# A fifth input buffer, the first layer's normalised input in another buffer, and a new order of the steps, in a four-layer graph network

**Trace summary.** The page is one execution under the profiler, slowest core; times in us unless marked ns, Lnnn a source line. Parts: engine busy times, 40 slices in busy tenths (PEclk is TensorE's granted clock), DMA queues, the critical chain, the costliest instruction groups (busy, mean ns, idle before and its releaser), DMA issues.

```text
span 1863.9 us, 39145 instructions
## 1 busy us (share of the span) xinstructions
PE 1775.7 (95%) x13188; PEld 1659.8 (89%) x13188; DVE 1702.8 (91%) x4800; ACT 1543.2 (83%) x3656; POOL 1045.1 (56%) x1425
## 2 busy tenths in 40 slices
PE   4889999999999999999999999999999999999984
PEld 3779999999999999999999998999999999999874
DVE  5789999999999999999999999999999999999873
ACT  4669888889888889988888988888988888988765
POOL 3335556665556665555666555666555665555545
PEclk9899999999999999999999999999999999999998
DMA  5000211211121211221120121121121111022000
GB/s 198 12 12 13 58 55 49 58 32 38 58 58 47 58 46 24 57 58 52 52 57 15 55 58 55 49 58 28 42 58 57 46 58 47 24 58 58 18 18 23
DMA packets 123141, 89.30 MB, mean 48 GB/s; under 512 B 71360, under 2 KB 106176, under 8 KB 122944
## 3 DMA queue, kind: packets, MB, share of 16 engines
q1 hardware_dynamic: 122944, 86.79, 16.4%
HBM read 53.22 MB, written 16.78 MB: 38 GB/s over the span
## 4 chain that ended last, share of the span: by engine, by line
ACT 31%; DVE 28%; PE 25%; POOL 6%; issue 5%; DMA 5%; SPq 0%; POOLq 0%; DVEq 0%; ACTq 0%
ACT prob L380 8%; DVE prob L480 7%; PE ps L549 7%; PE ps L551 6%; PE ps L550 6%; ACT prob L376 5%; DVE ht_lo L490 3%; ACT edge L373 2%; DMA out<-xs 2%; DVE prob L534 2%; ACT th L390 2%; DMA xs<-x 2%; ACT tp L390 2%; DVE prob L529 2%; POOL rstd L317 2%
## 5 line engine op out<-in xcount | busy, mean ns | idle before, releaser
L321 POOL TENSOR_TENSOR ht_lo<-h,ht_hi 128x256 fp32r<-128x256 f32 x384 | 343.9, 905 | 547.2 <-ACT ht_hi L363 543.2
L551 PE MATMUL ps<-ht_hi,pl 128*128 128x256 f32 x1536 | 433.3, 282 | 0.0
L380 ACT ACTIVATE prob<-prob,neg_max 128x512 f32<-128x512 f32 x384 | 285.0, 742 | 19.6 <-DVE neg_max L502 19.5
L502 DVE CUSTOM_DVE_ANT_0 prob<-prob,pen 128x512 f32<-128x512 f32 x384 | 276.7, 727 | 16.5 <-ACT prob L376 14.9
L551 PEld LDWEIGHTS ps<-ht_hi,pl 128*128 128x128 f32 x1536 | 291.5, 190 | 0.0
L376 ACT ACTIVATE prob<-ps,h 128x512 f32<-128x512 f32 x384 | 259.7, 695 | 3.4 <-PE ps L609 2.3
L480 DVE TENSOR_SCALAR prob<-xs,mean_var,rstd 128x256 f32<-128x256 f32 x512 | 252.6, 534 | 6.2 <-POOL rstd L317 4.0
L549 PE MATMUL ps<-wg_hi,ht_hi 128*128 128x258 f32 x768 | 232.2, 302 | 12.0 <-DVE ht_lo L490 10.7
L356 ACT ACTIVATE ht_hi<-ps 128x512 fp32r<-128x512 f32 x320 | 191.0, 597 | 38.5 <-PE ps L585 36.6
L585 PE MATMUL ps<-ident,prob 128*128 128x128 f32 x1280 | 191.1, 276 | 30.8 <-DVE prob L480 26.0
L550 PE MATMUL ps<-wg_lo,ht_hi 128*128 128x258 f32 x768 | 218.6, 285 | 0.0
(11 more groups left out here) (87 smaller groups left out, 5513.6 us busy)
## 6 DMA issues: line engine op xcount, KB each, us to landing
prob<-adj SPq DMA_DIRECT2D x32, 1024.0 KB, 5.2
xs<-x SPq DMA_DIRECT2D x32, 512.0 KB, 3.7
out<-xs SPq DMA_DIRECT2D x32, 512.0 KB, 3.9
pen<-pen SPq DMA_TRANSPOSE x128, 2.5
tprob<-L_gnn_a SPq DMA_DIRECT2D x2, 256.0 KB, 7.7
prob<-L_gnn_w_root SPq DMA_DIRECT2D x2, 256.0 KB, 8.1
prob<-L_gnn_w_rel SPq DMA_DIRECT2D x2, 256.0 KB, 7.4
tprob<-L_gnn_W SPq DMA_DIRECT2D x1, 256.0 KB, 4.0
```

Source lines behind the costliest of these rows:

```text
L321: pool.tensor_tensor(ht_lo[s][:, t, :], h[s][:, t, 0:D], ht_hi[s][:, t, 0:D].bitcast(F32), ALU.subtract).then_inc(whl_ready[s], 1)
L380: act.activation(prob[s][:, t, :], prob[s][:, t, :], ACT.Exp, scale=-1.0, bias=neg_max[s][:, t:t + 1], accum_out=row_sum[s][:, t:t + 1])\
L502: dve.tensor_tensor_reduce(prob[s][:, t, :], prob[s][:, t, :], penalties[s][:, t, :], -1.0, -LOWEST, ALU.add, ALU.min, neg_max[s][:, t:t + ...
L551: mm = pe.matmul(acc, ll, rh, start=False, stop=(j == len(pairs) - 1))
```

**Starting point.**

- median of 3 runs: 1866.94 us (1865.06 to 1868.03)
- the profiled execution: 1865.69 us, span 1863.9 us
- TensorE matmul (PE) busy: 1775.7 us, 95%
- VectorE (DVE) busy: 1702.8 us, 91%
- ScalarE (ACT) busy: 1543.2 us, 83%
- GpSimd (POOL) busy: 1045.1 us, 56%
- DMA, mean: 48 GB/s

**Computes.**

```python
# layer 0 (layer 1 alike, with W transposed, no relu at the end)
h = max(layernorm(x), 0);  Wh = h @ W
e = leaky_relu((Wh @ a1)[:, :, None] + (Wh @ a2)[:, None, :], 0.2)
x = x + relu(softmax(where(adj > 0, e, -big), axis=2) @ Wh)
# layer 2: two convolutions, each y = elu(h @ Wroot + b + (mask^T @ h / deg) @ Wrel), mask = (adj == 1)
h = max(layernorm(x), 0);  x = x + conv(conv(h))
# layer 3: as layer 0, softmax over axis=1, elu in the place of relu
x = x + elu(softmax(where(adj > 0, e, -big), axis=1) @ Wh)
```

**Change tried.**

`x` has five buffers for four slots: batch `b` uses `xs[b % 5]`, and its load waits for the store of batch `b - 5`, not of batch `b - 4`. The first layer's normalised input goes to the buffer `h`, which later holds that layer's values, and no longer to `prob`. So `nm` of layer 0 waits, from the second turn on, for the last low part of the values of the slot's batch before, and not for its own masks; the wait for the masks goes to the first `pr`, which overwrites the adjacency. All plans and the `STARTS` (62 us apart in both) are new. The scratch of the preparation and W3 are kept elsewhere, and batch 3's `x` is loaded without waiting for W3.

```diff
+INPUTS = 5
-    14.548:mk:0:0 15.441:mk:1:0 18.336:mk:2:0 18.478:st:0:0 18.479:av:0:0 18.480:st:0:1 20.265:av:0:1
-    22.131:nm:0:0 23.370:nm:0:1 25.004:lo:0:0 25.392:lo:0:1 31.903:qq:0:0 37.623:qq:0:1 43.116:pl:0:0
+    23.047:st:0:0 27.830:av:0:0 28.377:st:0:1 33.078:av:0:1 42.811:nm:0:0 44.583:nm:0:1 45.120:lo:0:0
+    47.244:lo:0:1 47.414:mk:0:0 53.333:mk:1:0 55.880:mk:2:0 70.844:qq:0:0 74.020:qq:0:1 76.271:iv:0:0
...
-DVE_PREPARE = [(23.38, 'g0', 0), (25.70, 'g1', 0), (33.46, 'g3', 0)]
+DVE_PREPARE = [(43.98, 'g0', 0), (47.04, 'g1', 0), (68.95, 'g3', 0)]
...
 SP_PLAN = """
-    0.000:la:0:0 18.478:lx:0:0 107.698:td:3:0 263.627:ou:3:0
+    0.000:lx:0:0 46.337:la:0:0 190.473:td:3:0 299.203:ou:3:0
 """
...
-        xs = slots("xs", [P, T, D])
+        xs = [sb(f"xs_{i}", [P, T, D]) for i in range(INPUTS)]
...
+        def xb(s, n):
+            return xs[(SLOTS * n + s) % INPUTS]
+
+        def first_normal(s, t):
+            return h[s][:, t, 0:D]
...
-        w3_raw = xs[3][:, 0:2, :]
+        w3_raw = xs[4][:, 0:2, :]
...
-        scratch = h[2][:, 0, 0:D]
+        scratch = pen1[3][:, 0, :].bitcast(F32)
...
             load_adj(2, 0)
+            load_x(3, 0)
             sp.wait_ge(w3_ready, 2)
-            load_x(3, 0)
...
                 elif what == "lx" and n:
-                    sp.wait_ge(out_stored[s], DMA * n)
+                    last_use = SLOTS * n + s - INPUTS
+                    if last_use < 0:
+                        sp.wait_ge(w3_ready, 2)
+                    else:
+                        sp.wait_ge(out_stored[last_use % SLOTS], DMA * (last_use // SLOTS + 1))
                     load_x(s, n)
...
                 elif what == "pr":
                     act.wait_ge(other_ps[s], 3 * n + g + 1)
+                    if i == 0 and t == 0:
+                        act.wait_ge(masks_ready[s], 3 * n + 3)
...
                 elif what == "nm":
-                    if i == 0:
-                        dve.wait_ge(masks_ready[s], 3 * n + 3)
+                    if i == 0 and n:
+                        dve.wait_ge(whl_ready[s], 12 * n)
+                    elif i == 0 and s == 3:
+                        dve.wait_ge(w1_turned, 1)
...
-                        nm = dve.tensor_scalar(normal(s, q), xs[s][:, q, :], mean_var[s][:, q, 0:1], rstd[s][:, q:q + 1],
+                        nm = dve.tensor_scalar((normal if i else first_normal)(s, q), xb(s, n)[:, q, :], mean_var[s][:, q, 0:1], rstd[s][:, q:q + 1],
                                                ALU.subtract, ALU.mult)
```

More of the change, by code:

```diff
@@ L19 @@
 GAT_OF_LAYER = {0: 0, 1: 1, 3: 2}
[L24 to L29, removed]
@@ L30 @@
-DVE_PREPARE = [(23.38, 'g0', 0), (25.70, 'g1', 0), (33.46, 'g3', 0)]
-POOL_PREPARE = [(36.50, 'lo3', 0), (44.93, 'cl', 0), (44.95, 'cl', 1), (44.97, 'cl', 2), (44.99, 'cl', 3)]
-PE_PLAN = """
[L33 to L41, removed]
+STARTS = [0.000, 61.837, 123.674, 185.511, 247.348, 309.185, 371.022, 432.859, 494.696, 556.533, 618.370,
+          680.207, 742.044, 803.881, 865.718, 927.555, 989.392, 1051.229, 1113.066, 1174.903, 1236.740,
+          1298.577, 1360.414, 1422.251, 1484.088, 1545.925, 1607.762, 1669.599, 1731.436, 1793.273,
+          1855.110, 1916.947]
@@ new lines @@
+PE_PREPARE = [(44.00, 'w1t', 0)]
+ACT_PREPARE = [(42.22, 'hi0', 0), (46.33, 'hi1', 0), (65.23, 'hi3', 0), (69.34, 'ch', 0), (69.36, 'ch', 1), (69.38, 'ch', 2), (69.40, 'ch', 3)]
+DVE_PREPARE = [(43.98, 'g0', 0), (47.04, 'g1', 0), (68.95, 'g3', 0)]
+POOL_PREPARE = [(69.33, 'lo3', 0), (73.45, 'cl', 0), (73.47, 'cl', 1), (73.49, 'cl', 2), (73.51, 'cl', 3)]
+PE_PLAN = """
+    42.811:tn:0:0 44.583:tn:0:1 46.273:vl:0:0 51.988:vl:0:1 53.570:vl:0:2 55.986:vl:0:3 62.443:ot:0:0
+    73.270:tr:0:0 78.182:tr:0:1 81.820:pd:0:0 86.695:tr:0:2 86.809:pd:0:1 87.897:tr:0:3 88.307:pd:0:2
+    93.828:pd:0:3 98.245:tn:1:0 100.734:vl:1:0 102.062:tn:1:1 103.683:vl:1:1 104.391:vl:1:2 105.339:vl:1:3
+    107.980:ot:1:0 117.230:tr:1:0 125.734:tr:1:1 127.299:pd:1:0 128.663:tr:1:2 129.840:pd:1:1 132.933:tr:1:3
+    133.912:pd:1:2 138.923:pd:1:3 144.975:tn:2:0 151.069:tn:2:1 154.107:wc:0:0 157.837:wc:0:1 160.405:wc:0:2
+    161.651:wc:0:3 164.227:ag:0:0 166.151:ag:0:1 168.072:ag:0:2 170.034:ag:0:3 172.073:tn:3:0 179.791:wc:1:0
+    180.225:tn:3:1 189.844:wc:1:1 192.965:wc:1:2 200.102:wc:1:3 205.833:ag:1:0 208.063:ag:1:1 210.661:ag:1:2
+    214.027:ag:1:3 227.230:tn:4:0 228.522:tn:4:1 231.664:vl:3:0 233.690:vl:3:1 234.129:vl:3:2 238.665:vl:3:3
+    240.913:ot:3:0 282.329:pd:3:0 284.977:pd:3:1 285.839:pd:3:2 287.621:pd:3:3
@@ L42 @@
 """
 ACT_PLAN = """
[L44 to L58, removed]
+    43.875:hi:0:0 46.880:hi:0:1 48.304:cp:0:0 50.580:wh:0:0 53.066:cp:0:1 54.712:wh:0:1 55.464:cp:0:2
@@ new lines @@
+    57.209:cp:0:3 65.693:pr:0:0 71.595:pr:0:1 71.617:ex:0:0 71.890:wh:0:2 71.954:pr:0:2 72.211:wh:0:3
+    75.643:tp:0:0 75.695:ex:0:1 77.846:pr:0:3 79.548:tp:0:1 82.361:ex:0:2 84.144:ro:0:0 87.005:tp:0:2
+    87.896:ex:0:3 88.307:ro:0:1 89.955:tp:0:3 92.445:ro:0:2 96.311:ro:0:3 99.219:hi:1:0 102.462:hi:1:1
+    103.683:cp:1:0 103.684:cp:1:1 103.879:wh:1:0 103.880:wh:1:1 104.849:cp:1:2 107.009:cp:1:3 108.180:wh:1:2
+    109.182:pr:1:0 109.444:wh:1:3 109.770:pr:1:1 110.150:pr:1:2 110.225:ex:1:0 117.362:tp:1:0 120.590:ex:1:1
@@ new lines @@
+    120.644:pr:1:3 123.104:ex:1:2 125.734:tp:1:1 129.682:ex:1:3 129.992:tp:1:2 133.730:tp:1:3 149.634:hi:2:0
+    154.396:hi:2:1 156.336:yh:0:0 160.271:yh:0:1 162.239:yh:0:2 163.274:yh:0:3 168.621:cn:0:0 169.651:ce:0:0
+    173.005:hi:3:0 174.474:cn:0:1 178.483:ce:0:1 183.478:yh:1:0 184.674:hi:3:1 193.668:yh:1:1 196.858:yh:1:2
+    201.807:yh:1:3 215.807:cn:1:0 218.167:ce:1:0 219.489:cn:1:1 219.490:ce:1:1 227.240:hi:4:0 230.333:hi:4:1
+    233.824:cp:3:0 234.368:cp:3:1 236.251:cp:3:2 238.665:cp:3:3 241.264:pr:3:0 249.772:pr:3:1 249.880:ex:3:0
@@ L59 @@
+    253.930:pr:3:2 256.206:hp:3:0 262.115:ex:3:1 263.704:sc:3:0 264.448:hp:3:1 269.297:ex:3:2 269.813:wh:3:0
+    270.665:pr:3:3 271.626:hp:3:2 273.907:sc:3:1 273.908:wh:3:1 274.230:ex:3:3 274.459:sc:3:2 275.171:hp:3:3
+    279.328:wh:3:2 279.329:sc:3:3 279.330:wh:3:3 283.128:on:3:0 283.366:ox:3:0 286.087:on:3:1 286.088:ox:3:1
+    287.801:on:3:2 287.808:ox:3:2 288.081:on:3:3 289.007:ox:3:3
 """
 DVE_PLAN = """
-    14.548:mk:0:0 15.441:mk:1:0 18.336:mk:2:0 18.478:st:0:0 18.479:av:0:0 18.480:st:0:1 20.265:av:0:1
@@ new lines @@
+    77.526:pl:0:0 79.500:qq:0:2 81.904:pl:0:1 82.677:qq:0:3 84.136:iv:0:1 87.005:pl:0:2 88.885:iv:0:2
+    91.535:iv:0:3 92.800:pl:0:3 93.612:st:1:0 93.819:av:1:0 95.116:nm:1:0 98.197:st:1:1 99.340:av:1:1
+    99.671:lo:1:0 100.671:nm:1:1 103.683:lo:1:1 109.233:qq:1:0 110.129:qq:1:1 116.174:qq:1:2 117.362:pl:1:0
+    123.325:qq:1:3 126.223:iv:1:0 127.661:pl:1:1 128.166:xo:1:0 128.648:iv:1:1 132.932:pl:1:2 133.330:iv:1:2
+    133.639:xo:1:1 136.229:st:2:0 136.273:pl:1:3 136.295:xo:1:2 136.470:av:2:0 138.381:iv:1:3 142.350:xo:1:3
@@ new lines @@
+    143.738:nm:2:0 144.048:st:2:1 145.094:av:2:1 150.665:nm:2:1 151.519:lo:2:0 155.937:lo:2:1 156.852:yl:0:0
+    160.485:yl:0:1 162.239:yl:0:2 163.437:yl:0:3 166.296:dg:0:0 166.801:uu:0:0 166.980:dg:0:1 168.621:uu:0:1
+    170.143:dg:0:2 170.693:cx:0:0 170.754:uu:0:2 171.717:dg:0:3 173.373:uu:0:3 177.119:lo:3:0 178.584:cx:0:1
+    186.600:lo:3:1 188.356:yl:1:0 195.594:yl:1:1 201.848:yl:1:2 203.302:yl:1:3 207.109:uu:1:0 212.940:uu:1:1
+    217.480:uu:1:2 217.825:uu:1:3 218.204:cx:1:0 219.505:cx:1:1 220.222:st:3:0 223.644:av:3:0 224.647:st:3:1
@@ L76 @@
+    225.716:av:3:1 225.761:nm:3:0 227.461:nm:3:1 230.600:lo:4:0 231.015:lo:4:1 242.425:qq:3:0 255.746:qq:3:1
+    258.319:iv:3:0 259.362:qq:3:2 272.689:iv:3:1 273.119:qq:3:3 273.444:iv:3:2 275.532:iv:3:3 285.311:om:3:0
+    286.633:om:3:1 287.808:om:3:2 289.913:om:3:3
 """
 POOL_PLAN = """
-    20.927:rs:0:0 21.873:rs:0:1 29.827:wl:0:0 36.455:wl:0:1 37.021:wl:0:2 37.729:wl:0:3 52.458:ad:0:0
-    59.491:ad:0:1 64.866:ad:0:2 65.691:rs:1:0 67.757:ad:0:3 72.328:rs:1:1 75.113:wl:1:0 76.409:wl:1:1
-    89.827:wl:1:2 92.107:wl:1:3 107.319:rs:2:0 123.549:rs:2:1 186.100:ad:2:0 188.882:ad:2:1 189.000:ad:2:2
@@ L81 @@
-    189.459:ad:2:3 193.189:rs:3:0 195.070:rs:3:1 228.071:lp:3:0 230.291:lp:3:1 233.072:wl:3:0 236.080:lp:3:2
-    240.157:wl:3:1 241.254:lp:3:3 244.761:wl:3:2 245.505:wl:3:3 252.032:ad:3:0 256.495:ad:3:1 257.042:ad:3:2
-    259.361:ad:3:3
+    39.244:rs:0:0 43.357:rs:0:1 71.215:wl:0:0 71.502:wl:0:1 72.137:wl:0:2 72.211:wl:0:3 85.091:ad:0:0
+    89.999:ad:0:1 92.831:ad:0:2 95.116:rs:1:0 96.311:ad:0:3 99.359:rs:1:1 114.528:wl:1:0 117.798:wl:1:1
+    124.361:wl:1:2 124.362:wl:1:3 138.987:rs:2:0 149.889:rs:2:1 219.124:ad:2:0 219.125:ad:2:1 221.674:ad:2:2
@@ L84 @@
+    221.675:ad:2:3 224.917:rs:3:0 226.219:rs:3:1 262.259:lp:3:0 268.474:lp:3:1 271.678:wl:3:0 274.043:lp:3:2
+    274.732:wl:3:1 275.779:lp:3:3 279.440:wl:3:2 279.536:wl:3:3 285.552:ad:3:0 287.001:ad:3:1 289.417:ad:3:2
+    298.255:ad:3:3
 """
 SP_PLAN = """
-    0.000:la:0:0 18.478:lx:0:0 107.698:td:3:0 263.627:ou:3:0
```

(28 more changed lines are left out.)

**Predicted.** The prediction took TensorE to bound the kernel past the fill, 32 batches costing about 1750 us that no buffer removes. Its sum was 1866.9 - 5 (head) - 3 (steady part) - 1 (end) = 1858 us, range 1842 to 1872 us.

**After the run.** Faster: a run takes 0.97% less time than it did.

The changed kernel takes 1847.69 us (median of 4 runs, 1847.04 to 1849.92) against 1866.93 us: a ratio of 0.9903, 95% interval 0.989 to 0.9915, or 19.2 us less. The profiled execution has a span of 1846.3 us against 1863.9 us. 1858 us and 9 us less had been forecast.

A forecast was written before the change was run, and what follows sets the result against it.

The forecast's parts named there:

- The head: Start of the kernel: statistics start once x lands, masks come later; first leaky scores, at 27.20 us before, about 5 us earlier.
- The end: Last 64 us, with TensorE busy 37.89: the last batch is overlapped a little longer, 1 us saved.
- The strongest danger that was named, a later drain: End: batches live longer (299 instead of 264 us), so it drains later; with 0.3 us waits, about 1876 us; slower: 0.18.
- The steady part: Between the ends: adjacency load and masks leave a slot's batch-to-batch path; perhaps 0.1 us a batch, some 3 us saved.
- 0.6 us of idle TensorE a batch: From 310 to 1240 us: only about 0.6 us of a batch's 54.7 us is idle TensorE, all the change can reach there.
- the 1.4 us that the prediction named: Steady part, 310 to 1240 us: VectorE's only DMA wait in 930 us is 1.4 us, so it almost never waits.

**Why the prediction was right about the direction and wrong about the size.**

The main cause of the measured 19.2 us is the new order of the steps, which the fifth input buffer makes possible. With the buffers changed and the old order kept, the kernel took 1860.4 us against 1866.3 us, so 5.9 us are the buffers' and the remaining 13 us the order's. (All times of this part that say when a batch is stored are read from one profiled execution of each kernel.) The new order can't be had without the buffers: on the queue of SyncE it puts the load of a batch's `x` at 0.0, ahead of the store of four batches before, at 299.2 less four steps of 61.8, or 51.9, which with four buffers would wait for each other; and it normalises the first input before the masks are made. By the times of the stores, the order took 2.2 us ahead of the first store, 5.4 us in the 28 intervals after it and 5.9 us in the last three. The early start is worth more than the 2.2 us show: with batch 0's masks alone put back ahead of its statistics the changed kernel took 1854.4 us in the place of 1847.7 us.

- **The head: 5 us forecast. The mechanism was right, but not all of it arrives.** The first normalised input no longer waits behind the masks for the adjacency: TensorE's first transposes went from 17.08 to 7.54 us. W1 then holds VectorE for 3.86 us, as forecast, and the first leaky scores came at 22.95 us against 27.20 us, 4.25 us earlier. With the masks put back the kernel lost 6.7 us. The sum missed what the new order costs in the fill: with the masks first the first store came at 200.9 us, where the old order has it at 194.2 to 196.8 us, 2.3 us of this are there at the first leaky scores already (29.5 against 27.2 us), and the rest is probably that a batch stays longer in work (299 in the place of 264 us in the plan). So the first store of the changed kernel is only 1.7 us earlier than before.
- **The end: 1 us forecast, 6.5 us measured. Mis-sized.** The last three intervals between stores sum to 107.1 us against 113.6 us. Probably the longer life of a batch that costs in the fill is given back here: when the batch before the last three is stored, more of these is done. The strongest danger that was named, a later drain, points the wrong way: with the masks first the new order filled 4 to 7 us later and drained 5.1 us faster (108.5 against 113.6 us).
- **The steady part: 3 us forecast, 9.4 us measured. This is the step that failed.** It said that TensorE bounds the kernel, that 32 batches cost what they cost, and that the change can only reach the ends and 0.6 us of idle TensorE a batch, of which it put down 0.1 us, since VectorE had almost no wait for a DMA. The measured 0.34 us a batch would have fitted into the 0.6 us; but TensorE was not what set the pace. With a third of the matmuls of the values' products left out, 24 of a batch's 412, the kernel before took 1861.3 us against 1865.1 us, and the interval between the stores of successive batches stayed where it was, at 55.3 us in the median; with the same cut the changed kernel stayed at 55.03 us. TensorE was 98.9% busy and not the bound. The Trainium skill, "Perfetto Trace Analysis", section "Identifying the Most-Contended Engine", warns that matmul busy time is no good measure of how near TensorE is to its limit, since matmuls are pipelined, and sends one to the arithmetic done and to the busy share of the weight loads. By the latter, 864.67 us of 930 or 93.0%, TensorE had room, and the runs with fewer matmuls agree.
- **The forecast looked at VectorE's waits for DMAs alone.** That it almost never waited for the adjacency was right, and the 1.4 us that the prediction named was its wait for `x`. But in the same 930 us the listed waits of VectorE of the kernel before sum to 32.8 us, nearly 2 us a batch, and 30.2 us of that are waits of at most 0.5 us for ScalarE; in the new order it waits 4.8 us, and TensorE 4.1 us in the place of 9.7. With the new buffers and the old order both sums stay (32.5 and 9.2 us), so it is the order that takes these waits away.
- **The wait for `x` had weight after all.** With the fifth buffer alone and the old order the kernel took 1860.6 us against 1865.1 us. The load of `x` had stood behind the landing of a store, 3.9 us in the median. Such waits on VectorE sum to only 3.0 us in the kernel before, but they fell where nothing was spare: the worst, of 1.40 us, lies in an interval between stores of 56.7 us, where 55.24 us is the median, and with both buffers changed and the old order that interval was 55.7 us. The other place of the normalised input gave nothing measurable under the old order (1860.4 us with both buffers changed, 1860.6 us with the fifth input buffer alone). The new order needs it, as it normalises before the masks are made.

Why did 28 us fewer waits on VectorE in 930 us give only some 3 us in 17 intervals (the order's 5.4 us in 28, or 0.2 us each)? VectorE's instructions became longer by as much. Its busy time for the same work rose from 52.6 to 54.6 us for each interval (885.98 and 922.09 us of 930, times 55.24 and 55.04 us). This too is the order's doing: with the new buffers and the old order VectorE is busy 886.89 us. The three kinds of instructions that grew most are the masking of the scores (from 146.4 to 159.0 us), the normalised input (131.1 to 155.1 us, with 264 and 269 of them in the stretch) and one of the three masks (20.6 to 28.6 us). The mask shows how: in this order it meets a subtraction of GpSimd in every batch. Its group in the kernel before (busy us, mean ns):

```profile
L456 DVE TENSOR_SCALAR pen<-prob 128x2048 bf16<-128x2048 int32 x17 | 20.6, 1209 | 0.0
```

In the changed kernel the mean is 1685 ns. VectorE and then GpSimd of the changed kernel, around 590 us:

```profile
587.32 1.22 DVE L469 TENSOR_SCALAR pen<-prob 128x2048 bf16<-128x2048 int32 x1
...
589.71 1.68 DVE L472 TENSOR_SCALAR pen<-prob 128x2048 bf16<-128x2048 int32 x1
```

```profile
589.58 0.74 POOL L334 TENSOR_TENSOR ht_lo<-h,ht_hi 128x256 fp32r<-128x256 f32 x1 [2.74 <-ACT ht_hi L376]
```

The mask before it, with GpSimd idle, took 1.22 us. This one began 0.13 us after GpSimd's instruction, which ran for 0.61 us more, and the mask is 0.46 us longer. With GpSimd's subtractions cut from 256 columns to 2 the same mask took 1218 ns again, the masking of the scores 145.1 us, and the whole kernel 1832.8 us; the normalised input fell only to 141.4 us. The Trainium skill, "SBUF — State Buffer", section "SBUF: two separate sides", says that VectorE and GpSimd share a pair of ports under an exclusive lock, which VectorE's instructions need in a two-port mode or with two inputs in SBUF, and that the one that comes second then waits for the whole of the other's instruction. The trace agrees as to who waits for whom; the delay of 0.46 us is less than the 0.61 us that GpSimd still ran.

What stays open is which handover sets the 55.2 us of the kernel before. That it was neither TensorE's work nor the wait for `x` is shown; that it was a ring of short waits between VectorE, ScalarE and TensorE in their fixed orders is argued from those waits, and from their going with the order, and was not tested. How the drain's 6.5 us divides between the longer overlap and a better order of the last steps was not tested either. That VectorE's time beside GpSimd is part of what sets the pace of the changed kernel rests on one run, which also made GpSimd's results ready sooner.

**What to carry to other kernels.**

When two engines are busy 95% and more of a stretch, as here, neither need be the bound: take away a little work of the one suspected, and see whether the interval moves before calling it the floor. Sum all waits of an engine for one batch, not those for one cause; many waits of 0.3 us make 2 us here. And read a buffer's worth with the order that it permits: by itself the fifth buffer gave 4 to 6 us, and with the order that needs it 19 us.

**What was not expected of the hardware.**

- VectorE at 99.1% busy is not VectorE at its work: for the same instructions its time rose by 2 us a batch, from 52.6 to 54.6 us, and with GpSimd's subtractions made small it was 52.5 us. For the mask the trace shows that the added time was spent beside a GpSimd instruction. An occupancy close to full may hold waits of this kind, and they aren't listed as waits.
- Of the 30 us of VectorE's busy time in 930 us that went when GpSimd's instructions were made small (922.09 to 891.57 us), only 0.31 us an interval, some 5 us in these 930 us, came back as time; ScalarE's results were what VectorE then waited for (28 us of listed waits in the place of 4.8 us).
